# A lead-in by chunks of four heads, and a ring of three PSUM banks for the transposes of a graph attention kernel

**Profile.** The page is one execution under the profiler, slowest core; times in us unless marked ns, Lnnn a source line. Parts: engine busy times, 40 slices in busy tenths (PEclk is TensorE's granted clock), DMA queues, the critical chain, the costliest instruction groups (busy, mean ns, idle before and its releaser), DMA issues.

```text
span 265.1 us, 5262 instructions; the slowest of 8 cores (263.0 to 265.1 us)
## 1 busy us (share of the span) xinstructions
PE 245.9 (93%) x1980; PEld 178.4 (67%) x1980; DVE 207.7 (78%) x372; ACT 185.1 (70%) x329; POOL 79.9 (30%) x54
## 2 busy tenths in 40 slices
PE   7499999268999999999999999999999999999994
PEld 7377899156876676766766667667677676676652
DVE  2769763318688889899898898988989988899851
ACT  1354320408798888978988889888888888798830
POOL 2280085101117802969310177861000010100101
PEclk9869999859999999999999999999999999999998
DMA  6971899999000020020235741101100000030001
GB/s 144 309 246 73 193 221 189 175 221 194 21 0 2 0 82 0 0 83 2 79 120 121 148 93 29 55 2 59 62 0 4 1 0 2 0 121 0 2 2 61
DMA packets 12458, 20.67 MB, mean 78 GB/s; under 512 B 2192, under 2 KB 6800, under 8 KB 12432
## 3 DMA queue, kind: packets, MB, share of 16 engines
q1 hardware_dynamic: 11568, 17.18, 26.5%
q0 software_dynamic: 864, 3.15, 4.3%
HBM read 9.31 MB, written 1.57 MB: 41 GB/s over the span
## 4 chain that ended last, share of the span: by engine, by line
PE 78%; SPq 6%; DMA 6%; DVE 3%; issue 3%; ACT 3%; POOL 0%; DVEq 0%
PE ps_t L686 36%; PE ps_o L705 18%; PE ps_s L674 16%; SPq L258 6%; DMA ks<-xb 3%; PE ps_s L641 3%; DMA xb<-in_x 2%; PE ps_o L641 2%; PE ps_o L713 1%; PE ps_o L654 1%; DVE xb L477 1%; ACT prob L424 1%; PE ps_o L617 1%; DVE pT L560 1%; ACT xb L395 0%
## 5 line engine op out<-in xcount | busy, mean ns | idle before, releaser
L424 ACT ACTIVATE prob<-prob,nmax 128x1024 f32<-128x1024 f32 x96 | 110.6, 1152 | 37.2 <-DVE nmax L551 36.9
L551 DVE CUSTOM_DVE_ANT_0 prob<-ps_s,mask 128x1024 f32<-128x1024 f32 x96 | 116.1, 1210 | 8.2 <-PE ps_s L674 8.2
L686 PE MATMUL ps_t<-ident,prob 128*128 128x128 f32 x768 | 114.0, 278 | 0.9 <-DVE pT L560 0.6
L686 PEld LDWEIGHTS ps_t<-ident,prob 128*128 128x128 f32 x768 | 85.7, 140 | 43.2 <-issue 24.2
L560 DVE COPY pT<-ps_t 128x512 f32<-128x512 f32 x98 | 67.4, 689 | 25.6 <-PE ps_t L686 24.3
L674 PE MATMUL ps_s<-ks,qs 96*128 96x512 f32 x192 | 67.9, 435 | 8.9 <-issue 8.9
L431 ACT COPY pT<-ps_t 128x512 f32<-128x512 f32 x94 | 54.1, 576 | 3.0 <-PE ps_t L686 2.4
L705 PE MATMUL ps_o<-pT,v 128*32 128x256 f32 x768 | 51.0, 385 | 0.0
L325 POOL TENSOR_TENSOR x_res<-o_sb,x_res 128x256 f32<-128x256 f32 x11 | 8.0, 728 | 109.8 <-DVE o_sb L575 109.8
L674 PEld LDWEIGHTS ps_s<-ks,qs 96*128 96x128 f32 x192 | 30.0, 192 | 10.4 <-issue 9.7
L705 PEld LDWEIGHTS ps_o<-pT,v 128*32 128x32 f32 x768 | 20.2, 109 | 16.3 <-issue 7.5
(11 more groups left out here) (54 smaller groups left out, 122.4 us busy)
## 6 DMA issues: line engine op xcount, KB each, us to landing
adj_t<-in_adj POOLq DMA_DIRECT2D x6, 512.0 KB, 3.6
ks<-k_parts SPq DMA_DIRECT2D x12, 192.0 KB, 4.0
ks<-xb SPq DMA_DIRECT2D x12, 192.0 KB, 7.8
qs<-q_parts SPq DMA_DIRECT2D x12, 192.0 KB, 8.0
qs<-xb SPq DMA_DIRECT2D x12, 192.0 KB, 3.2
x_res<-in_x SPq DMA_DIRECT2D x4, 384.0 KB, 3.7
xb<-in_x SPq DMA_DIRECT2D x3, 384.0 KB, 9.0
out<-x_res SPq DMA_DIRECT2D x3, 384.0 KB, 2.5
```

Source lines behind the costliest of these rows:

```text
L424: nc.scalar.activation(p[:], p[:], ACT.Exp, bias=nmax[pair % 2][:, s, h:h + 1], scale=-1.0, accum_out=rsum[pair % 2][:, s, h:h + 1]).then_ ...
L551: nc.vector.tensor_tensor_reduce(out=prob[u % P_SLOTS][:], in0=ps_s[:, b:b + 2, :], in1=mask[t % (2 * PAIR)][:].rearrange("p (a n) -> p a ...
L686: last = nc.tensor.transpose(ps_t[half][:, 0, P * k:P * (k + 1)], prob[u % P_SLOTS][:, cols], ident[:])
```

**Starting point.**

| what | value |
|---|---|
| time, median of 3 runs | 266.72 us |
| time of the profiled execution | 266.84 us |
| its span, slowest core | 265.1 us |
| TensorE matmul busy | 245.9 us (93%) |
| VectorE busy | 207.7 us (78%) |
| ScalarE busy | 185.1 us (70%) |
| GpSimd busy | 79.9 us (30%) |
| mean granted TensorE clock | 0.971 |

**Computes.**

```python
def _L0_gnn_ref(input_graph, adj, Wq, bq, Wk, bk, Wv, bv, beta):
    B, N, D, H = (8, 512, 384, 12)
    HD = D // H
    def _split_heads(x):
        b, n, _ = x.shape
        return x.reshape(b, n, H, HD).transpose(0, 2, 1, 3)
    q = _split_heads(input_graph @ Wq + bq)
    k = _split_heads(input_graph @ Wk + bk)
    v = _split_heads(input_graph @ Wv + bv)
    scores = jnp.einsum('bhqd,bhkd->bhqk', q, k) / jnp.sqrt(jnp.asarray(HD, input_graph.dtype))
    adj_e = adj[:, None, :, :]
    scores = scores + beta * adj_e
    scores = jnp.where(adj_e > 0, scores, jnp.asarray(-9000000000000000.0, scores.dtype))
    probs = jax.nn.softmax(scores, axis=-1)
    out = jnp.einsum('bhqk,bhkd->bhqd', probs, v)
    return out.transpose(0, 2, 1, 3).reshape(input_graph.shape[0], input_graph.shape[1], D)
h = jnp.maximum(_layernorm(x, axis=-1), 0.0)
x = x + _L0_gnn_ref(h, adj, Wq, bq, Wk, bk, Wv, bv, beta)
```

**Patch.** The lead-in goes by chunks of four heads. The projection blocks come in a new order (K for the first half of the rows, Q0 and K for the second half of a chunk, mixed with the next chunk's), the weights load in two pieces, and the keys of a chunk are staged side by side for all 1024 rows, so that a stacking transfer carries one piece of one head. SyncE issues those of the keys and of the last query chunk, GpSimd those of the first two query chunks. A unit waits for its own head's pieces, the first unit for the first chunk's. The biases load as rows and are transposed on TensorE, and the low part of the value weights moves from GpSimd to VectorE.

In PSUM, `ps_t` has three banks and `ps_o` one. From the 21st transposed half on, the halves and the outputs of the groups, transposed back, take the three banks in turn. The next group is accumulated in `ps_o` once ScalarE has copied the sums of the last group out of it. The output is turned one step later than before, ahead of the second half of that step instead of behind it. All first halves are copied by VectorE and all second halves by ScalarE, also in the last units.

The core of the diff:

```diff
-INVERT_AT, WEIGH_AT, MOVE_AT, TURN_AT, DIVIDE_AT = 3, 2, 10, 11, 13
+INVERT_AT, WEIGH_AT, MOVE_AT, TURN_AT, DIVIDE_AT = 3, 2, 10, 12, 13
 STEPS = UNITS + DIVIDE_AT
+T_BANKS = 3
+RING_FROM = 10
+K0, K1, Q0, Q1 = range(4)
+BLOCK_ORDER = ((K0, 0), (Q0, 0), (K0, 1), (K1, 0), (Q0, 1), (K1, 1), (K0, 2), (K1, 2), (Q0, 2),
+               (Q1, 0), (Q1, 1), (Q1, 2))
+FIRST_OF_HALF1 = BLOCK_ORDER.index((K1, 0))
+TURN_DURING = BLOCK_ORDER.index((K0, 1))
+W_PIECES = ((0, 1), (1, KC))
...
-STACKS = [(0, j) for j in range(GH)] + [(s, j) for j in range(GH) for s in (1, 2)]
-DVE_HALVES = 3
+DVE_HALVES = 0
...
+def turned_order():
+    order = []
+    for step in range(STEPS):
+        u, n = step - 1, due(step, TURN_AT)
+        if 0 <= u < UNITS:
+            order.append((u, 0))
+        if n is not None:
+            order.append((n, "o"))
+        if 0 <= u < UNITS:
+            order.append((u, 1))
+    first = 2 * RING_FROM
+    banks, last, here = {}, {}, {}
+    for i, turned in enumerate(order):
+        b = i % 2 if i < first else (i - first) % T_BANKS
+        banks[turned], last[turned] = b, here.get(b)
+        here[b] = turned
+    return banks, last
+T_BANK, T_BEFORE = turned_order()
...
+        ps_t = [bank(f"ps_t{i}") for i in range(T_BANKS)]
+        ps_o = bank("ps_o")
+        ps_h = (*ps_t, ps_o)
+        ps_v = (ps_t[2], ps_o)
...
+        def stack_q0(queue, c, j):
+            for g, (_, b) in enumerate(TERMS):
+                queue.dma_start(qs[HD * g:HD * (g + 1), GH * c + j, :],
+                                stage(Q0, c, b)[HD * j:HD * (j + 1)]).then_inc(st_q0[c][j], DMA)
...
+            for i in range(4):
                 load_x(i)
-            load_w(0, Wk, wk_ld)
-            load_x(3)
+            load_w(0, Wk, wk_ld[0], 0)
+            load_w(1, Wq, wq_ld[0], 0)
+            for i, src in enumerate((bk, bq)):
+                sp.dma_start(b_rows[KC * i:KC * (i + 1), :], src.rearrange("(c p) -> c p", p=P)).then_inc(b_ld, DMA)
             load_x(4)
-            load_bias(b_k, bk, bk_ld)
-            load_w(2, Wv, wv_ld)
-            load_w(1, Wq, wq_ld)
+            load_x(5)
+            load_w(0, Wk, wk_ld[1], 1)
+            load_w(1, Wq, wq_ld[1], 1)
+            sp.dma_start(w_raw[2][:], Wv.rearrange("(c p) n -> p c n", p=P)).then_inc(wv_ld, DMA)
...
-            def stack(s, j):
-                is_k, half = s < 2, s % 2
-                if s < 3:
-                    sp.wait_ge(kq_lo, (s + 1) * KC)
-                else:
-                    sp.wait_ge(late_lo, KC)
-                for g, parts in enumerate(TERMS):
-                    rows = slice(HD * g, HD * (g + 1))
-                    to = ks[rows, j::GH, CW * half:CW * (half + 1)] if is_k else qs[rows, j::GH, :]
-                    sp.dma_start(to, stage[s][HD * j:HD * (j + 1), parts[0 if is_k else 1]]).then_inc(st_ld[s][j], DMA)
-            for s, j in STACKS:
-                if s == 2 and j == 0:
-                    sp.wait_ge(wk_lo, KC)
-                    sp.wait_ge(wq_lo, 1)
-                    sp.wait_ge(wv_lo, 1)
-                stack(s, j)
+            def stack_k(c, j):
+                for g, (a, _) in enumerate(TERMS):
+                    sp.dma_start(ks[HD * g:HD * (g + 1), GH * c + j, :],
+                                 k_stage[c][HD * j:HD * (j + 1), a]).then_inc(st_k[c][j], DMA)
+            for c in range(KC):
+                sp.wait_ge(kq_lo, BLOCK_ORDER.index((K1, c)) + 1)
+                for j in range(GH):
+                    stack_k(c, j)
+            sp.wait_ge(kq_lo, BLOCK_ORDER.index((Q0, KC - 1)) + 1)
+            for j in range(GH):
+                stack_q0(sp, KC - 1, j)
...
+            for c in range(KC - 1):
+                pool.wait_ge(kq_lo, BLOCK_ORDER.index((Q0, c)) + 1)
+                if c == 0:
+                    pool.wait_ge(wk_lo, KC)
+                    pool.wait_ge(wq_lo, len(W_PIECES))
+                else:
+                    pool.wait_ge(wv_lo, 1)
+                for j in range(GH):
+                    stack_q0(pool, c, j)
...
+            split_h(0)
+            split_h(1)
...
+            split_wk(0)
+            split_h(2)
+            split_h(3)
+            split_wq(0)
+            split_wk(1)
             stage_high(0)
-            act.wait_ge(wq_ld, DMA)
-            nc.scalar.activation(wq[:, 0].bitcast(f32r), w_raw[1][:], ACT.Copy, scale=-SCALE).then_inc(wq_hi, 1)
+            split_wq(1)
             stage_high(1)
             for t in range(TPH, NT):
                 split_h(t)
-            for m in range(2, EARLY_BLOCKS):
+            stage_high(2)
+            act.wait_ge(wv_ld, DMA)
+            nc.scalar.copy(wv[:, 0].bitcast(f32r), w_raw[2][:]).then_inc(wv_hi, 1)
+            for m in range(3, EARLY_BLOCKS):
...
+            dve.wait_ge(wv_hi, 1)
+            nc.vector.tensor_tensor(wv[:, 1].bitcast(f32r), w_raw[2][:], wv[:, 0], ALU.subtract).then_inc(wv_lo, 1)
+            stage_low(3)
             dve.wait_ge(beta_ld, DMA)
             nc.vector.tensor_scalar(nbeta[:], nbeta[:], -1.0, None, ALU.mult).then_inc(c_neg, 1)
-            dve.wait_ge(bq_ld, DMA * KC)
-            nc.vector.tensor_scalar(nbq[:], b_q[:], -SCALE, None, ALU.mult).then_inc(c_neg, 1)
-            dve.wait_ge(wq_hi, 1)
-            nc.vector.scalar_tensor_tensor(wq[:, 1].bitcast(f32r), w_raw[1][:], -SCALE, wq[:, 0],
-                                           ALU.mult, ALU.subtract).then_inc(wq_lo, 1)
-            dve.wait_ge(c_neg, 2)
-            for m in range(KC, EARLY_BLOCKS):
+            dve.wait_ge(c_neg, 1)
...
+                if u in (4, 8):
+                    for j in range(GH):
+                        dve.wait_ge(st_k[u // 4][j], STACKED)
...
+                                        ps_t[T_BANK[n, "o"]][:, 0, 0:PAIR * P].rearrange("p (h d) -> p h d", d=HD),
...
                     for j in range(GH):
-                        pe.wait_ge(st_ld[0][j], STACKED)
-                if t == 0 and h < GH:
-                    for k in (1, 2):
-                        pe.wait_ge(st_ld[k][h], STACKED)
+                        pe.wait_ge(st_k[0][j], STACKED)
+                if t == 0:
+                    pe.wait_ge(st_k[h // GH][h % GH], STACKED)
+                    pe.wait_ge(st_q0[h // GH][h % GH], STACKED)
                 if t == TPH and h < GH:
-                    pe.wait_ge(st_ld[3][h], STACKED)
+                    pe.wait_ge(st_q1[h], STACKED)
...
+            def wait_bank(turned):
+                last = T_BEFORE[turned]
+                if last is None:
+                    if T_BANK[turned] == 2:
+                        pe.wait_ge(kq_full, 2)
+                elif last[1] == "o":
+                    pe.wait_ge(o_done, last[0] + 1)
+                else:
+                    pe.wait_ge(pt_moved[last[1]], last[0] + 1)
             def turn_probs(u, half):
                 if half == 0:
                     pe.wait_ge(exp_done, u + 1)
-                if u >= 1:
-                    pe.wait_ge(pt_moved[half], u)
+                wait_bank((u, half))
                 for k in range(TPH):
                     cols = slice(CW * half + P * k, CW * half + P * (k + 1))
-                    last = nc.tensor.transpose(ps_t[half][:, 0, P * k:P * (k + 1)], prob[u % P_SLOTS][:, cols], ident[:])
+                    last = nc.tensor.transpose(ps_t[T_BANK[u, half]][:, 0, P * k:P * (k + 1)], prob[u % P_SLOTS][:, cols], ident[:])
...
-                    if n >= 2:
-                        pe.wait_ge(o_done, n - 1)
+                    if n >= 1:
+                        pe.wait_ge(o_moved, n)
                     else:
-                        pe.wait_ge(kq_full, 2 + n)
+                        pe.wait_ge(kq_full, 3)
...
+                    last = nc.tensor.matmul(ps_o[HD * j:HD * (j + 1), 0, 0:PAIR * P], v[:, k, HD * h:HD * (h + 1)],
...
             def turn_output(n):
                 pe.wait_ge(o_moved, n + 1)
+                wait_bank((n, "o"))
                 for s in range(PAIR):
-                    last = nc.tensor.transpose(ps_o[n % 2][:, 0, P * s:P * (s + 1)], oT[n % 2][:, s], ident[:])
+                    last = nc.tensor.transpose(ps_t[T_BANK[n, "o"]][:, 0, P * s:P * (s + 1)], oT[n % 2][:, s], ident[:])
                 last.then_inc(ot_done, 1)
+            warm(WARM_UP)
             for t in range(TPH):
                 turn_h(t)
-            for m in range(KC):
+                warm(WARM_AFTER[t])
+            for m in range(EARLY_BLOCKS):
                 for n in range(len(TERMS)):
                     project_kq(m, n)
-                    if m == KC - 1 and n < 2:
+                    if m == 0 and n == len(TERMS) - 1:
+                        turn_biases()
+                    if m == TURN_DURING and n < 2:
                         for t in (TPH + 2 * n, TPH + 2 * n + 1):
                             turn_h(t)
-            for m in range(KC, EARLY_BLOCKS):
-                for n in range(len(TERMS)):
-                    project_kq(m, n)
```

(127 more changed lines are left out.)

66 lines of the change are left out of this document (32 added, 34 removed).

**After the run.** Faster: a run takes 7.2% less time than it did.

The changed kernel takes 247.51 us (median of 4) against 266.67 us before, a ratio of 0.9285 with a 95% interval of 0.9267 to 0.9304.

The account below looks back on a forecast made before the run. The prediction took the stacking of keys and queries to bound the lead-in and TensorE the loop over 96 units. Sum: 266.7 - 8.5 (lead-in) - 3.7 (loop) = 254.5 us, range 248.5 to 261.

Parts of the forecast that it names:

- The lead-in's bound: Ahead of the loop: stacking of keys and queries holds the first scores until 55.41 us; after the change TensorE itself, about 46 us.
- The lead-in's size: Start of the kernel: earlier first scores remove about 8 to 9 us from the end, entered in the sum as 8.5 us.
- Why the stacks land earlier: Lead-in: first scores need 12 key and 3 query transfers instead of 18 larger ones; key chunk complete near 42 us.
- The two issuers: Lead-in: SyncE issues the first scores' 12 key transfers and GpSimd their 3 query transfers, instead of SyncE alone issuing 18.
- The loop's size: Loop: a third transpose bank recovers a third to a half of 0.11 us over about 90 units, 3 to 5 us.
- The single bank for the sums: Loop: the single output bank costs a wait only if the copy of the sums comes late, which its place avoids.

**Why the prediction was wrong.**

The direction was right, and that the gains of the lead-in and of the loop add up, but both terms of the sum were too small: 12.2 us were forecast, 8.5 for the lead-in and 3.7 for the loop, and 19.2 us measured (266.67 to 247.51 us). The main cause of the measured outcome is that scores no longer wait for the stacking of keys and queries (8.9 us of TensorE's idle time before, none after): with the lead-in changed and the PSUM banks left as they were, the kernel took 254.82 instead of 267.07 us, 12.25 us less. The second cause is the PSUM part: with it alone, in the old lead-in, the kernel took 259.45 instead of 266.90 us, 7.45 us less.

**The lead-in's bound: right in kind, misread in place.** The prediction took the scores at 55.41 us for the first ones. They are the first of head 1; head 0 was scored at 45.36 and 47.41 us, and the wait of 7.4 us stands behind it, for 24 of the 36 stacks, not for the 18 that the prediction counted. That "TensorE itself" would bound the start after the change was right: its chain holds no transfer from 23.36 to 46.47 us. That the gain of 8 to 9 us came out for this point was in part luck. The nine projection blocks and five value tiles, which the prediction saw done at about 46 us, were done at 42.4; but two more value tiles and the scores of head 0, 4.1 us together, stand ahead of the scores of head 1, which start at 46.3 to 46.5 us.

**The lead-in's size: the step that failed first.** The term of 8.5 us measured 12.25. The prediction counted only how much earlier the scores at 55.41 us would come, 8 to 9 us. They came 9.1 us earlier (7.4 us of waiting, and 1.7 us by which TensorE reaches them sooner), and the other 3 us follow within six units: a second wait of 1.5 us at 66.7 us, for later stacks, went as well, and so did 1.6 us that the matmuls behind the long idle time took more, at a granted clock of 0.50 from 52 to 58 us. That is 12.2 us in all; by unit 8 the changed kernel is 11.7 us ahead. The second wait and the slower matmuls stood in the trace before: the 8.9 us of idle are 7.4 + 1.5, and unit 2's scores took 1.19 us where later ones take 0.46. The Trainium skill, "TensorE: Matmul & The Clock Gate", section "Part 1: The HAM clock gate", says that the throttled state is the default and activity releases it. The trace agrees: 0.66 in 50 to 60 us behind the gap before, 1.00 in the same stretch after.

**Why the stacks land earlier: half right.** The prediction's reason was that the first scores need fewer transfers. When the changed kernel was made to wait for two of its three chunks ahead of the first scores of head 1, the bytes that the kernel before had needed there, it took 247.69 us and waited 0.25 us. So there the smaller need is only slack; all of these bytes had landed by 46.1 us, where the same scores started at 55.4 us before. The stream starts at 21.8 us instead of 25.2 and runs at 225 instead of 197 GB/s from 30 to 50 us. The smaller need counts in two other places. With one issuer for all stacks the same scores still started at 45.4 us, 1 us after the key stacks of the second chunk had begun to be issued. And head 3, whose scores had waited 1.5 us at 66.7 us for the last stacks, was scored at 54.55 us, while the last query stacks were issued until 61.0. Whether longer rows make the higher rate was not measured, nor what the earlier start of the stream comes from: the projection blocks come in a new order, and the change also puts five matmuls that only keep TensorE busy between its first transposes, with a granted clock of 0.83 instead of 0.66 from 10 to 20 us.

**The two issuers.** The prediction took the split over SyncE and GpSimd as part of the early start. It wasn't needed for it: giving the query stacks of the kernel before to GpSimd left it at 267.06 us, and taking GpSimd's stacks away from the changed kernel left the maximum of unit 2 at 46.3 us (47.2 with two issuers). It is worth 5.8 us of another kind (253.32 us without it): on the slowest core ScalarE then waited 4.9 us to stage a late query block, over data whose stacks one issuer sends until 70.3 us.

**The loop's size: the step that failed second.** The term of 3.7 us measured 7.3 to 7.45. The prediction had a unit at 2.01 us, 1.90 us without stalls, and counted "a third to a half of 0.11 us", a share for which it gave no row. The period was 2.035 us (matmuls counted in a window of 40 us, whose edges cut groups of units, gave 19.9 units instead of 19.7), and it fell to 1.947: 0.088 us a unit, about two thirds of the 0.135 that were there. With the three banks given fixed roles instead of turns the kernel took 253.17 us: 5.66 of the 7.3 us in this lead-in are the turns. In 106 us of the loop all waits of TensorE's weight loads fall from 24.1 us with fixed roles to 16.7 with turns, and those for ScalarE's copy of a second half from 2.3 us to none. Which of these waits set the period stays open. The other 1.65 us come with the output's own bank and later turn and the single bank for the sums, which were not tried apart.

**The single bank for the sums.** The prediction said that it costs nothing where the copy of the sums stands. The profile bears it out in the main: TensorE sat idle 0.6 us ahead of the values' matmuls in the whole changed kernel.

**What to carry to other kernels.**

When a start waits for transfers, size the gain by the whole stretch that the transfers disturb, until the new and the old order of work run at the same period: the first wait, the later ones, and the matmuls at half clock behind them. Before adding an issuer, see how busy the DMA engines are: at 0.92 a second one brought nothing here and its company made each issue longer, while at 0.72, with smaller transfers, it was worth 5.8 us. Banks that two engines empty were worth 5.7 us more in turns than in fixed roles, though TensorE's busy column was full with either.

Waits put down to "issue" and to an engine are to be added up before they are compared: here the same wait changed its name from one kernel to the next.

**What the runs showed of the hardware that was not expected.**

- TensorE's busy column was full at both speeds: 39.99 of 40 us at 2.035 us a unit, 40.00 of 40 us at 1.947. The 4% between them showed in the period and in the waits of its weight loads (25.1 us in 106 us of the loop before, 16.7 after).
- The time of an issue on SyncE followed the load of the DMA engines: 0.9 to 1.0 us for a 192 KB key stack while SyncE alone issued, and 1.79 us in the mean for 12 of them where GpSimd issued 12 others from 38.1 to 44.7 us. With all stacks of the changed kernel from SyncE and the DMA engines 0.72 busy, its first 12 stacks of 128 KB took 7.57/12 = 0.63 us each.
- The DMA engines moved 214 and 215 GB/s for a full busy share with stacks of 192 KB in rows of 2 KB, and 234 and 244 GB/s with 128 KB in rows of 4 KB mixed with 64 KB in rows of 2 KB, so smaller transfers weren't slower here. What made the difference was not run.
